# Three accumulating transfers of the output bias, issued in one place instead of three

## The chip, the cores and the metric

One Trainium2 chip, of which the kernel uses one core. The metric is the device time of one execution in microseconds (us), lower is better. The kernel before takes 362.69 us as the median of three runs (361.85 to 363.12).

## What is computed

Both halves of a transformer block on 2048 tokens of 512 numbers. The first is a mixture of four experts whose three weight matrices are one and the same context matrix of the expert; a token's number decides its expert. The second is a feed-forward net with quantised activations and ternary weights.

```
x = x + experts(layernorm(x))          # silu(h C^T) * (h C^T) then C, C = ctx[expert]
n = layernorm(x)
h = gelu(silu(quant(rmsnorm(n)) @ sign(w1).T + b1))      # 2048 wide
h = layernorm(h) * ln_g + ln_b
x = x + quant(rmsnorm(h)) @ sign(w2).T + b2
```

The bias b2 (512 numbers, the same for every token) is part of the last line. The kernel adds it to the rows of x in SBUF ahead of time, by transfers that accumulate.

## The kernel before

Tokens are sorted by expert and gathered into T = 16 slots of 128 rows (x_slots, 16 times 512 numbers per partition). UNITS = 19 units of expert work (a slot that holds two experts takes two units) run in a software pipeline of STEPS = 21 steps (0 to 20); in step i the unit i is at its first product, unit i-1 at its second, unit i-2 is added to x (L915), slot i+2 is normalised for the experts (L772, L403 to L407, L446), and slot j = i-5 is normalised and quantised for the feed-forward net: L921 and L926 statistics, L430 and L433 reciprocal root on POOL, L929 centring into q_row on DVE, which counts xc_ok up, L943 maximum, L959 to L967 the factor qmul, L442 the quantisation on POOL, then a transpose on PE and q1T. Each engine has its own program order; semaphores tie them together.

The steps also prepare the weights. In steps 11 to 18 POOL rounds two pieces of weight each (L454, 128 x 1024, in place), ACT takes their signs (L565), and SP transposes them by DMA into halves (weight_T, L346), piece after piece: 0 to 7 are w1, 8 to 15 are w2. SP's order at the end is: pieces 8 to 13; then, once all first products are done (mm1), ln_g is broadcast to 128 partitions (L361, 1 MB); piece 14; then, once all second products are done (mm2), ln_b in the same way (L364, 1 MB); piece 15.

The output bias is added by residual(m), m = 0 to 3: POOL waits until the slots 4m to 4m+3 have been centred (xc_ok), and issues one transfer of 1 MB that reads b2 and adds it to these four slots in SBUF (L420, L421). res_ok[m] counts its landing; output(t) on DVE (L1018) waits for res_ok[t // 4]. residual(0), (1) and (2) stand in the steps with j = 3, 7 and 11, which are steps 8, 12 and 16, between the subtraction of L446 and the rounding of L454. residual(3) follows the last step (L488).

After the steps DVE goes through centre(1, 1), evacuate_q(15), scale_shift(0, 0) and scale_shift(1, 1), and so on in pairs of tiles. centre(t, p) is L987 (the negative mean) and L992 (add it, times ln_g, into nrm[p]). nrm lies over the place from which pieces of w2 are transposed, and so for t < 2 it waits for wT_in[1][t]: t = 0 for the pieces 8 to 11, t = 1 for the pieces 12 to 15 (L990, L991). scale_shift is L999 and for t = 0 waits for ln_b (L998). centre(0, 0) stands within step 20.

Of the kernel before, what the change touches and what calls it, by code (L numbers as in the profile page):

```python
# [31 lines left out]
T = TOKENS // P  # L32
UNITS = T + E - 1
# [14 lines left out]
def build(nc, x, itok, ctx, w1, b1, ln_g, ln_b, w2, b2, out):  # L48
# [7 lines left out]
    with stack:  # L56
# [234 lines left out]
        def pieces_of(i, first):  # L291
            return (2 * (i - first), 2 * (i - first) + 1) if 0 <= i - first < PIECES else ()
# [4 lines left out]
        def slot(j):  # L297
            return 0 <= j < T
# [14 lines left out]
        def raw_piece(w, k):  # L313
            if w == 0:
                return w_raw[0][:, k * PIECE:(k + 1) * PIECE].rearrange("p (c d) -> p c d", d=D)
            return w_raw[1].rearrange("p (c f) -> p c f", f=F)[:, :, k * (F // PIECES):(k + 1) * (F // PIECES)]

        def apart(eng, *waits):
            for w, v in waits:
                after(eng, w, v)  # L320
            eng.nop(nofuse=True)
# [48 lines left out]
        def _(pool):  # L370
# [24 lines left out]
            def gather(j):  # L395
                nc.gpsimd.indirect_dma_start(  # L396
                    out=slot_x(j), out_offset=None, in_=x_rows,
                    in_offset=bass.IndirectOffsetOnAxis(ap=gidx[:, j:j + 1], axis=0),
                ).then_inc(x_first if j < 2 else x_head if j < HEAD else x_rest, 16)

            def rstd_one(j, p):
                apart(pool, (ln1_mv, j + 1))
                nc.gpsimd.tensor_scalar(ve1[:, p:p + 1], mv1[:, p, 1:2], EPS, None, ALU.add).then_inc(ln1_ve, 1)  # L403
                pool.wait_ge(ln1_ve, j + 1)
                nc.gpsimd.tensor_tensor(rstd1[:, p:p + 1], ve1[:, p:p + 1], neghalf[:, 0:1], ALU.pow).then_inc(ln1_rstd, 1)
                apart(pool, (ln1_rstd, j + 1))
                nc.gpsimd.tensor_scalar(nmr1[:, p:p + 1], mv1[:, p, 0:1], rstd1[:, p:p + 1], -1.0,  # L407
                                        ALU.mult, ALU.mult).then_inc(ln1_nmr, 1)
# [10 lines left out]
            def residual(m):  # L419
                pool.wait_ge(xc_ok, 4 * (m + 1))  # L420
                nc.gpsimd.dma_start(x_slots[:, 4 * m * D:4 * (m + 1) * D].rearrange("p (s d) -> p s d", d=D),  # L421
                                    b2.rearrange("(a c d) -> a c d", a=1, c=1).broadcast_to([P, 4, D]),
                                    accum_op=ALU.add).then_inc(res_ok[m], 16)

            def step(i):
                p = i % 2
                j = i - 5
                if slot(j):
                    apart(pool, (ln2_mv, j + 1))
                    nc.gpsimd.tensor_scalar(ve2[:, j % 2:j % 2 + 1], mv2[:, j % 2, 1:2], 1.0 + EPS, EPS * EPS,  # L430
                                            ALU.mult, ALU.add).then_inc(ln2_ve, 1)
                    pool.wait_ge(ln2_ve, j + 1)
                    nc.gpsimd.tensor_tensor(rq[:, j % 2:j % 2 + 1], ve2[:, j % 2:j % 2 + 1], neghalf[:, 0:1],  # L433
                                            ALU.pow).then_inc(rq_ok, 1)
                if slot(i + 2):
                    rstd_one(i + 2, p)
                for n in (HEAD + 2 * i, HEAD + 2 * i + 1):
                    if slot(n):
                        gather(n)
                if slot(j):  # L440
                    apart(pool, (qmul_ok, j + 1), (xc_ok, j + 1))
                    nc.gpsimd.tensor_scalar(q_row[:, j % 2, :], q_row[:, j % 2, :], qmul[:, j % 2:j % 2 + 1],  # L442
                                            MAGIC + HALF_BITS, ALU.mult, ALU.add).then_inc(row_q, 1)
                if slot(i + 2):
                    apart(pool, (h_ok, i + 3), (hhi_ok, i + 3))
                    nc.gpsimd.tensor_tensor(h_half[:, 1, :], h32[:, :], h_half[:, 0, :], ALU.subtract).then_inc(hlo_ok, 1)  # L446
                if slot(j) and j % 4 == 3 and j + 1 < T:
                    residual(j // 4)
                if i == ROUND0:
                    pool.wait_ge(winv_ok, 1)  # L450
                for n in pieces_of(i, ROUND0):
                    w, k = divmod(n, PIECES)
                    piece = raw_piece(w, k)
                    nc.gpsimd.tensor_scalar(piece, piece, winv[:, w:w + 1], MAGIC, ALU.mult, ALU.add).then_inc(rounded, 1)  # L454

            for i in range(STEPS):
                step(i)

            def norm3(t, p):
# [853 lines left out]
```

## Time and profile before

| what | value |
|---|---|
| median of three runs | 362.69 us (361.85 to 363.12) |
| the profiled execution | 362.93 us |
| its span from first to last instruction | 361.1 us |
| PE busy | 287.6 us, 80% |
| DVE busy | 300.3 us, 83% |
| ACT busy | 277.8 us, 77% |
| POOL busy | 212.1 us, 59% |
| POOL's DMA queue (q0) | 12.59 MB, 13.9% of the 16 DMA engines' span |
| SP's DMA queue (q1) | 18.94 MB, 18.6% |

PE is the matrix engine, DVE the vector engine, ACT the scalar engine, POOL GpSimd, SP the engine that only issues DMAs here. Busy shares are averages over the whole span; what bounds a stage is read from who waits for whom in it. L421 is line 421 of the kernel. In a timeline row the columns are the start in us, the duration in us, the engine, the line, the operation, what it writes and reads, the count of merged instructions, and in brackets the idle time of the engine ahead of it and who ended it.

### The profile page before, as it was taken

Reading aid. Unit: us, or ns where it says so; the run is one execution under the profiler, and the core shown is the slowest. Engines: PE = TensorE matmul, PEld = TensorE weight load, DVE = VectorE, ACT = ScalarE, POOL = GpSimd, SP = SyncE. Lnnn points to the kernel's source line nnn. Section 1 sums busy time; section 2 is a strip of 40 time slices with the busy share of each in tenths; the row PEclk is TensorE's granted clock in tenths of the full one; section 3 lists DMA queues with packets and bytes.
Section 4 is the critical chain, followed back from the end, with each engine's and each line's share of the span. In section 5 each row is a group of like instructions: output and inputs, shape, how many; then the busy total and the mean of one; then the engine's idle time right before and its main releaser. Section 6 shows DMA issues by size and latency. Waiting matters only on the chain.

```text
span 361.1 us, 6163 instructions
## 1 busy us (share of the span) xinstructions
PE 287.6 (80%) x1802; PEld 145.5 (40%) x1802; DVE 300.3 (83%) x509; ACT 277.8 (77%) x304; POOL 212.1 (59%) x264
## 2 busy tenths in 40 slices
PE   0237769979998997988992789979797979986483
PEld 0225445545554553444340243534343444433151
DVE  5769864569998988899739999999999999999951
ACT  3756674799987587656788869999999999999420
POOL 3462375636686788676616533657485676758362
PEclk9999989999999999999997869999999999999878
DMA  6916959300025039529955300100000000000011
GB/s 238 314 39 199 379 205 386 108 0 3 2 38 81 3 72 149 102 41 180 203 134 121 60 0 0 54 5 29 31 31 31 30 29 31 29 31 29 0 58 61
DMA packets 27151, 31.92 MB, mean 88 GB/s; under 512 B 18144, under 2 KB 18160, under 8 KB 26352
## 3 DMA queue, kind: packets, MB, share of 16 engines
q1 hardware_dynamic: 22448, 18.94, 18.6%
q0 software_dynamic: 4672, 12.59, 13.9%
q8 instruction: 17, 0.28, 0.3%
q14 instruction: 14, 0.11, 0.1%
HBM read 23.09 MB, written 4.19 MB: 76 GB/s over the span
## 4 chain that ended last, share of the span: by engine, by line
PE 44%; DVE 25%; issue 12%; POOL 9%; ACT 4%; DMA 4%; DVEq 1%; POOLq 0%; SPq 0%; ACTq 0%
PE ps L1127 16%; PE ps L1161 10%; PE ps L1238 8%; DVE pair_s L1003 5%; DVE stage L999 4%; PE ps L1091 2%; PE ps L1231 2%; DMA stage<-in_ctx_dram 2%; PE ps L1110 2%; PE ps L1166 2%; POOL stage L454 2%; POOL h_buf L446 2%; DMA out_dram<-ct,gidx 1%; DVE halves L792 1%; DVE q_row L929 1%
## 5 line engine op out<-in xcount | busy, mean ns | idle before, releaser
L1161 PE MATMUL ps<-halves,q1T 128*128 128x512 f16 x256 | 63.9, 395 | 14.6 <-issue 13.8
L1127 PE MATMUL ps<-ct,hT 128*128 x228 | 56.9, 387 | 4.8 <-issue 3.8
L1127 PE MATMUL ps<-ct,gT 128*128 x228 | 53.2, 383 | 2.6 <-ACT gT L585 1.9
L1238 PE MATMUL ps<-halves,stage 128*128 128x512 f16 x224 | 50.7, 379 | 1.2 <-DVE stage L982 1.2
L483 POOL DMA_INDIRECT out_dram<-ct,gidx x16 | 26.5, 1654 | 28.2 <-DVE ct L1023 26.0
L1161 PEld LDWEIGHTS ps<-halves,q1T 128*128 128x128 f16 x256 | 23.9, 100 | 46.6 <-issue 22.8
L992 DVE SCALAR_TENSOR_TENSOR stage<-stage,pair_s,hT 128x2048 f32<-128x2048 f32 x16 | 37.9, 2369 | 0.6
L999 DVE SCALAR_TENSOR_TENSOR stage<-stage,pair_s,ct 128x2048 f32<-128x2048 f32 x16 | 37.4, 2344 | 1.1 <-POOL pair_s L463 1.1
L628 ACT ACTIVATE ct<-stage,pair_s 128x2048 bf16<-128x2048 f32 x16 | 32.0, 2001 | 6.0 <-DVE pair_s L987 5.8
L570 ACT ACTIVATE stage<-ps,a 128x1024 f32<-128x1024 f32 x32 | 34.6, 1105 | 2.6 <-PE ps L1166 2.5
L1003 DVE TENSOR_REDUCE pair_s<-stage 128x1 f32<-128x2048 f32 x16 | 36.4, 2277 | 0.0
L635 ACT ACTIVATE ct<-stage 128x2048 bf16<-128x2048 f32 x16 | 30.6, 1910 | 5.6 <-DVE stage L999 5.6
L1127 PEld LDWEIGHTS ps<-ct,hT 128*128 x228 | 21.8, 99 | 28.5 <-issue 10.2
L1127 PEld LDWEIGHTS ps<-ct,gT 128*128 128x128 f16 x228 | 22.2, 99 | 26.6 <-issue 5.7
L585 ACT ACTIVATE gT<-ps 128x1024 f16<-128x1024 f16 x19 | 19.3, 1016 | 17.3 <-PE ps L1091 17.2
L473 POOL TENSOR_SCALAR stage<-stage,pair_s 128x2048 f32<-128x2048 f32 x14 | 27.7, 1977 | 6.9 <-DVE pair_s L1015 5.9
L1238 PEld LDWEIGHTS ps<-halves,stage 128*128 128x128 f16 x224 | 21.1, 98 | 26.2 <-DVE stage L982 1.7
L622 ACT ACTIVATE stage<-stage 128x2048 f32<-128x2048 f32 x16 | 30.5, 1906 | 0.1
L442 POOL TENSOR_SCALAR q_row<-q_row,qmul 128x512 f32<-128x512 f32 x16 | 15.7, 983 | 19.5 <-DVE qmul L967 19.5
L396 POOL DMA_INDIRECT x_slots<-in_x_dram,gidx x16 | 16.6, 1035 | 13.9 <-DVE gidx L721 9.0
L536 ACT ACTIVATE hT<-ps 128x1024 f16<-128x1024 f16 x16 | 16.3, 1020 | 9.7 <-PE ps L1091 9.7
L951 DVE SCALAR_TENSOR_TENSOR g<-ps,slot_c,silu 128x512 f32<-128x512 f32 x19 | 14.2, 749 | 10.1 <-ACT silu L590 9.9
(181 smaller groups left out, 598.1 us busy)
## 6 DMA issues: line engine op xcount, KB each, us to landing
stage<-in_L_ffn_w_dram SPq DMA_DIRECT2D x2, 4096.0 KB, 15.1
stage<-in_ctx_dram SPq DMA_DIRECT2D x4, 1024.0 KB, 9.1
x_slots<-in_L_ffn_b_dram POOLq DMA_DIRECT2D x4, 1024.0 KB, 9.8
hT<-in_L_ffn_ln_g_dram SPq DMA_DIRECT2D x1, 1024.0 KB, 6.3
ct<-in_L_ffn_ln_b_dram SPq DMA_DIRECT2D x1, 1024.0 KB, 5.4
x_slots<-in_x_dram,gidx POOLq DMA_INDIRECT x16, 3.8
out_dram<-ct,gidx POOLq DMA_INDIRECT x16, 4.1
halves<-stage SPq DMA_TRANSPOSE x14, 3.7
```

The costliest lines, as they stand in the source:

```text
L473: nc.gpsimd.tensor_scalar(q2[p], nrm[p], qmul2[:, p:p + 1], MAGIC + HALF_BITS, ALU.mult, ALU.add).then_inc(q2_ok, 1)
L483: nc.gpsimd.indirect_dma_start(out=out_rows, out_offset=bass.IndirectOffsetOnAxis(ap=gidx[:, t:t + 1], axis=0), in_=o_sb[p], in_offset=Non ...
L570: nc.scalar.activation(hid[p][:, part], ps_z[:, part], ACT.Silu, scale=a1[:, t:t + 1]).then_inc(act_ok, 1)
L622: nc.scalar.activation(hid[p], hid[p], ACT.Gelu, accum_out=hsum[:, p:p + 1]).then_inc(gelu_ok, 1)
L628: nc.scalar.activation(squares, hid[p], ACT.Square, bias=negmu[:, p:p + 1], accum_out=ssq[:, p:p + 1]).then_inc(ssq_ok, 1)
L635: nc.scalar.activation(squares, nrm[p], ACT.Square, accum_out=ssr[:, p:p + 1]).then_inc(ssr_ok, 1)
L992: nc.vector.scalar_tensor_tensor(nrm[p], hid[p], negmu[:, p:p + 1], g_bc, ALU.add, ALU.mult).then_inc(cen_ok, 1)
L999: nc.vector.scalar_tensor_tensor(nrm[p], nrm[p], rstd3[:, p:p + 1], b_bc, ALU.mult, ALU.add).then_inc(nrm_ok, 1)
L1003: nc.vector.tensor_reduce(am2[:, p:p + 1], nrm[p], AX.X, ALU.max, apply_absolute_value=True).then_inc(am2_ok, 1)
L1127: last = nc.tensor.matmul(dst, lhsT(a * KD + k), ct[:, bass.ds(off + (b * KD + k) * D, D)], start=(n == 0 and k == 0), stop=(n == 2 and k ...
L1161: nc.tensor.matmul(bank(n), q1T[:, t * D + k * P:t * D + (k + 1) * P], w1T[:, n * 4:(n + 1) * 4, k, :], start=(k == 0), stop=False)
L1238: last = nc.tensor.matmul(ps_o[p], q2T[p][:, k * P:(k + 1) * P], w2T[:, k, :], start=(k == 0), stop=(k == KF - 1))
```

## The change

The condition in the step that issues residual(0), (1) and (2) goes. The three are issued one after another ahead of step 20 (UNITS + 1), behind step 19. residual(3) stays where it was. What each of them waits for and moves is as before.

```
-                if slot(j) and j % 4 == 3 and j + 1 < T:
-                    residual(j // 4)
                 if i == ROUND0:
                     pool.wait_ge(winv_ok, 1)
...
             for i in range(STEPS):
+                if i == UNITS + 1:
+                    for m in range(T // 4 - 1):
+                        residual(m)
                 step(i)
```

## Rows read from the trace of the kernel before

**Rows 1.** The page, part 4: the chain's shares of the span, by engine.

```profile
PE 44%; DVE 25%; issue 12%; POOL 9%; ACT 4%; DMA 4%; DVEq 1%; POOLq 0%; SPq 0%; ACTq 0%
```

**Rows 2.** Chain in order of time, steps 12 to 14: start, us, what.

```profile
132.16 0.93 POOL x_slots L421
...
144.69 0.22 DVE amr L959
```

**Rows 3.** Timeline of SP: ln_b and the transpose of piece 15.

```profile
185.83 0.35 SPq L364 DMA_DIRECT2D ct<-in_L_ffn_ln_b_dram  x1
186.23 1.24 SPq L346 DMA_TRANSPOSE halves<-stage  x1
```

**Rows 4.** Issue to landing, transposes issued at 153.08, 135.89, 163.00, 164.91, 186.23.

```profile
halves<-stage SPq DMA_TRANSPOSE x1, 3.1
...
halves<-stage SPq DMA_TRANSPOSE x1, 9.1
...
halves<-stage SPq DMA_TRANSPOSE x1, 7.9
...
halves<-stage SPq DMA_TRANSPOSE x1, 6.9
...
halves<-stage SPq DMA_TRANSPOSE x1, 6.0
```

**Rows 5.** Timeline of DVE: centre(1, 1) and the two scale-shifts behind it.

```profile
192.82 2.60 DVE L992 SCALAR_TENSOR_TENSOR stage<-stage,pair_s,hT 128x2048 f32<-128x2048 f32 x1
...
196.15 2.35 DVE L999 SCALAR_TENSOR_TENSOR stage<-stage,pair_s,ct 128x2048 f32<-128x2048 f32 x1 [0.39 <-POOL pair_s L463]
199.22 2.35 DVE L999 SCALAR_TENSOR_TENSOR stage<-stage,pair_s,ct 128x2048 f32<-128x2048 f32 x1 [0.71 <-POOL pair_s L463]
```

**Rows 6.** Line 421, and the stretch 162.00 to 169.75 (last columns: clock, DMA, GB/s).

```profile
L421 POOL DMA_DIRECT2D x_slots<-in_L_ffn_b_dram x4: 1325/1356/1447, 104.0 to 193.2; - x4
...
DMA to landing us min/median/max: 9.6/9.8/10.5
...
162.00:169.75 7.75, 6.61 (x41) 3.14 (x39) 7.46 (x12) 4.58 (x6) 4.82 (x6) 1.00 1.09 158
```

**Rows 7.** Timeline of DVE: L929 beside the roundings of steps 15 and 16.

```profile
154.88 1.15 DVE L929 TENSOR_TENSOR q_row<-x_slots,mv 128x512 f32<-128x512 f32 x1
...
161.64 2.52 DVE L929 TENSOR_TENSOR q_row<-x_slots,mv 128x512 f32<-128x512 f32 x1
```

**Rows 8.** Timeline of POOL: roundings of steps 15 and 16, steps 19 and 20.

```profile
153.28 2.21 POOL L454 TENSOR_SCALAR stage<-stage,winv 128x1024 f32<-128x1024 f32 x2
...
160.01 1.35 POOL L421 DMA_DIRECT2D x_slots<-in_L_ffn_b_dram  x1
160.91 2.70 POOL L454 TENSOR_SCALAR stage<-stage,winv 128x1024 f32<-128x1024 f32 x2
...
179.25 0.69 POOL L442 TENSOR_SCALAR q_row<-q_row,qmul 128x512 f32<-128x512 f32 x1 [1.00 <-DVE qmul L967]
187.96 0.61 POOL L430 TENSOR_SCALAR ve<-mv 128x1 f32<-128x1 f32 x1 [8.01 <-DVE mv L926]
```

**Rows 9.** Timelines, steps 10 and 11; last, PE's waits, 100 to 175 (total, times, longest).

```profile
109.90 1.90 PE L1127 MATMUL ps<-ct,hT 128*128 x8 [1.29 <-issue]
...
113.94 0.75 DVE L951 SCALAR_TENSOR_TENSOR g<-ps,slot_c,silu 128x512 f32<-128x512 f32 x1 [0.85 <-ACT silu L590]
...
119.00 0.61 POOL L430 TENSOR_SCALAR ve<-mv 128x1 f32<-128x1 f32 x1 [1.05 <-DVE mv L926]
...
PE ps L1127 <- issue: 3.4, 4, 1.3
```

**Rows 10.** DMA queues, 135 to 140 us, then 162 to 168 (packets, MB, share).

```profile
q0 software_dynamic: 400, 0.82, 92.0%
...
q0 software_dynamic: 448, 0.92, 103.5%
q1 hardware_dynamic: 99, 0.01, 2.9%
```

## The prediction

> **What bounds the kernel now.** I read the page's chain first: PE 44%, DVE 25%, POOL 9% of a span of 361.1 us [rows 1]. That is an average over stages, and the change touches two of them, so I went through the chain in order of time, then through the timelines of POOL and DVE at steps 8 to 17 and 19 to 20, then through the DMA queues. The page's DMA line tells which bytes moved, not who waited for them, so the waits had to be read from the code beside the landings.
>
> In steps 11 to 14 the path runs along POOL, and one of the moved instructions lies on it: 0.93 us of L421 in step 12; it ends where L959 on DVE waits for POOL's root in step 14 [rows 2]. In steps 14 to 17 it runs along DVE. From step 18 it is PE, ACT and DVE in turn, and after the last step DVE: centring of tiles 0 and 1 (L992), scale and shift (L999), maxima.
>
> One condition there leaves no trace because it is met just in time. centre(1, 1) waits for wT_in[1][1], that is for the transposes of weight pieces 12 to 15. Piece 15 is issued at 186.23 and lands 6.0 us later, at 192.23 [rows 3, 4]; the L992 behind it starts at 192.82 [rows 5]. The slack is 0.59 us.
>
> **The change, part by part.** What goes from steps 8, 12 and 16 is an issue of 1.36 us on POOL and a transfer of 1 MB that lands 9.8 us later: 2.0 us until its packets begin, then some 7.7 us in which all 16 DMA engines are busy [rows 6].
>
> Step 12: POOL is the path, so the 0.93 us of the chain are gained [rows 2]. DVE, PE and ACT, which are next, stand in that stage behind POOL's reciprocal roots, so they move up with it.
>
> Step 16: without L421 the rounding pair of L454 starts 0.90 us earlier, where L421 stands now (160.01 against 160.91). That matters through DVE. The L929 that meets this pair took 2.52 us; the one that met the pair of step 15 took 1.15 us [rows 7]. In step 15 L929 began 1.60 us after the pair and came through just behind its end; in step 16 it began 0.73 us after the pair and was held until the end of both pieces [rows 7, 8]. With the earlier start it begins 1.63 us after the pair, as in step 15, so I take 2.52 - 1.15 = 1.37 us (bounds 0, if what held it was something else, and 1.37).
>
> Step 8: POOL itself loses nothing that counts. But PE stood 1.29 us with no releaser in step 10, while this transfer was in flight. Downstream only the smallest of the waits it caused can be won: 0.85 us on DVE (PE 1.29, POOL 1.05) [rows 9]. Bounds 0 and 0.85; I take 0.85, because PE has four gaps of this kind from 100 to 175 us, 3.4 us in all [rows 9], and the three that count (1.29, 1.09 and 0.82) lie within the three transfers.
>
> Sum of what is gained up to step 17: 0.93 + 1.37 + 0.85 = 3.15 us. The lower end is 0.9 us, with step 12 alone, and a little below it if an earlier L454 hits another DVE instruction. From here on "new clock" is the old time less 3.15 us.
>
> What is added stands in front of step 20: three issues back to back, some 4.1 us with 1.36 us each. POOL's last instruction of step 19 ends at 179.94 and its next one waited 8.01 us for DVE [rows 8]. The issues fit into that with 3.9 us to spare, so on POOL they cost nothing. They wait for nothing either: the centred rows that they need are the 12 of steps up to 16. If POOL had to hold the third issue until the first transfer is done, it would be some 3 us late for the row root of tile 15; who waits for that (q1 of tile 15, norm3 of tile 0) stands behind the wait of the next paragraph anyhow.
>
> **The transfers** are another matter. On the new clock the first is issued at 176.8, its packets begin at 178.8, and with 7.7 us each the three fill the DMA engines to 186.5, 194.2 and 201.9. The fourth, issued as before after step 20, comes right behind them. Into this fall ln_b, issued by SP at 185.83 - 3.15 = 182.7, and piece 15 at 183.1 [rows 3]. In the kernel before, this stretch was free of residuals and the two took 6.4 us from the issue of ln_b to the landing of piece 15.
>
> What a transfer of SP's queue does beside a residual is seen three times. Transposes that took 3.1 us on a free queue took 9.1, 7.9 and 6.9 us when a residual was in flight, and each landed after that residual's last packet [rows 4]. From 135 to 140 us the queue of POOL moved 400 packets and that of SP, with a transpose waiting from about 137.5, none; from 162 to 168 us it was 448 against 99, as many as the last small rows of b1 that stood ahead of the transposes [rows 10]. So SP's queue comes through when a residual runs out, with perhaps one turn in its middle.
>
> Now the sum. ln_b is ready at about 183.5 and goes when the first residual is through, 3 us later. Piece 15 stands behind ln_b in SP's queue. By then the second residual is in, and piece 15 goes after that one, 7.7 us more. It lands at 182.7 + 6.4 + 3 + 7.7 = 199.8. The ends for this landing are far apart: 189.1 (no hindrance) and 215.2 (behind all four). I take 199.8, one residual for each of the two transfers, as each of the three rows shows one residual waited out.
>
> DVE stands at L992 from 189.7 on the new clock to 199.8. Queued behind it on DVE are the q1 of tile 15, both scale-shifts, the maxima and the a1 of the second half; behind these wait ACT (silu of tile 3 needs the centring, mean_square the scale-shift) and PE (inverse_rows(1), first_half of tile 4). Nothing of the tail can run ahead. What is won back are the idle times of 0.39 and 0.71 us ahead of the two L999 [rows 5], as tile 0's and tile 1's root will be long there: 1.1 us.
>
> End: 199.8 - 192.8 - 1.1 = 5.9 us later than before. The profiled execution took 362.93 us (span 361.1), so 368.8; the median of the runs is 0.24 us below it, so **368.6 us**.
>
> The output tiles' wait for the residual itself (output(0), near 221 us) is met even with three queued: the first lands before 190.
>
> **A rule to weigh.** The Trainium skill, DMA: Bandwidth & Descriptors, section "Queues, rings and completion order", says that each DMA engine goes round the queues it has work for and hands over after a packet, typically 9 to 17 descriptors. [rows 10] agree with it only for the small rows of b1. By it a residual (528 packets, 33 per engine) would give way every 2.1 to 4.0 us, an estimate from that page and the 7.7 us; ln_b and piece 15 would wait one such turn each, and the end would be 362 to 366 us.
>
> **The rivals.**
> First, piece 15 comes in time. Its mechanism is the handing over between the two queues on each DMA engine: if it is quick, ln_b and piece 15 run at nearly their old pace and the 3.15 us of steps 8 to 17 stay won: 362.69 - 3.15 = 359.5 us, faster. The point from which it decides is a landing at 192.8 on the new clock (362.93 + 192.8 - 192.82 - 1.1 = 361.8), 3.7 us after the undisturbed 189.1. For it: the 99 packets that did get through in the middle of a residual [rows 10]. Against it: the three transposes that did not [rows 4].
>
> Second, equal sharing: the pair gets half of the engines, its 5.2 us of transfer take 10.4, piece 15 lands at 194.3 and the end is near 363.1 us; 362 to 365.
>
> Third, SP's queue starves until the backlog is gone. ln_b and piece 15 land behind the three (207.5) or the four (215.2): 376 or 384 us. For it: no transpose got through in the middle of a residual [rows 10].
>
> Fourth, the early gain isn't there (the stalls on PE and DVE have another cause) and the late wait is: 369 to 372 us.
>
> That the change doesn't do as it says is not open: the order on POOL is program order.
>
> **How the numbers follow.** Forecast with its own range of 365 to 374: 0.42. In time: 0.15. Equal sharing or short turns: 0.15. Starved: 0.22. No early gain: 0.06. A measurement of this kernel can tell about 0.3% (1.1 us) from no change. Faster by more than that: the first rival and the luckiest of the second, 0.17. Within it: 0.08, most of the second. Slower: 0.75. The range leaves out the first rival and the end of the third: 361 to 383 us.
>
> **What would show it.** Right: L929 of step 17 near 1.15 us and L430 of step 13 right behind L454, no L421 between; the start of the first L921 of step 20 about 3 us earlier; three L421 near 177 to 181; then DVE idle for some 10 us ahead of the second L992, with piece 15 landing at its start, and ln_b landing later than 5.4 us. Wrong: piece 15 landing within 7 us of its issue, DVE without that idle time, or an idle time of 20 us. The prediction would also be wrong if POOL's third issue were held up beyond 190 us, or if POOL were late for step 20.

## The result, and the profile after

The kernel after takes 371.81 us (median, 369.82 to 372.49) against 362.74 us before: a ratio of 1.0263, 95% interval 1.0229 to 1.0297, so it is 9.1 us slower. Its profiled execution took 369.82 us. Behind L454 every line number of before is one higher in it; that rounding itself is L452.

The page, its span, the chain's shares, the group of the centring and the issues of DMAs (KB each, us to landing):

```profile
span 368.1 us, 6163 instructions
...
PE 36%; DVE 25%; issue 14%; POOL 10%; DMA 7%; ACT 4%; DVEq 1%; POOLq 0%; SPq 0%; ACTq 0%
...
L993 DVE SCALAR_TENSOR_TENSOR stage<-stage,pair_s,hT 128x2048 f32<-128x2048 f32 x16 | 37.7, 2353 | 15.4 <-DMA halves<-stage 14.8
...
x_slots<-in_L_ffn_b_dram POOLq DMA_DIRECT2D x4, 1024.0 KB, 21.0
ct<-in_L_ffn_ln_b_dram SPq DMA_DIRECT2D x1, 1024.0 KB, 9.5
```

Against [rows 1] the share of DMA rises from 4% to 7%, and one group has a new wait: 14.8 us in one instruction, ended by the transposes into halves. The timelines of DVE, SP and POOL say where.

```profile
186.16 0.14 DVE L988 TENSOR_SCALAR pair_s<-pair_s 128x1 f32<-128x1 f32 x1
201.15 2.35 DVE L993 SCALAR_TENSOR_TENSOR stage<-stage,pair_s,hT 128x2048 f32<-128x2048 f32 x1 [14.85 <-DMA halves<-stage]
203.42 0.42 DVE L901 TENSOR_SCALAR q1T<-ps 128x512 f16<-128x512 f16 x1
203.75 4.61 DVE L1000 SCALAR_TENSOR_TENSOR stage<-stage,pair_s,ct 128x2048 f32<-128x2048 f32 x2
```

```profile
179.35 0.35 SPq L364 DMA_DIRECT2D ct<-in_L_ffn_ln_b_dram  x1
179.74 5.65 SPq L346 DMA_TRANSPOSE halves<-stage  x1
```

```profile
172.72 0.69 POOL L442 TENSOR_SCALAR q_row<-q_row,qmul 128x512 f32<-128x512 f32 x1 [1.01 <-DVE qmul L968]
173.36 4.08 POOL L421 DMA_DIRECT2D x_slots<-in_L_ffn_b_dram  x3
181.49 0.60 POOL L430 TENSOR_SCALAR ve<-mv 128x1 f32<-128x1 f32 x1 [4.04 <-DVE mv L927]
```

These answer to [rows 5], [rows 3] and [rows 8]. DVE stands 14.85 us ahead of the second centring. Piece 15, issued at 179.74, lands 21.3 us later (its issue in the DMA view of this stretch), at 201.04, and the centring starts 0.11 us behind. The idle times of 0.39 and 0.71 us ahead of the two scale-shifts are gone: both run in one piece. On POOL the three issues take 4.08 us, and POOL still waits 4.04 us for DVE behind them.

What was won earlier is read from the starts of the statistics on DVE, one per step. Those of steps 8 and 20, before and then after:

```profile
97.43 0.68 DVE L921 BATCH_NORM_STATS2 st<-x_slots 128x6 f32<-128x512 f32 x1
...
186.72 0.69 DVE L921 BATCH_NORM_STATS2 st<-x_slots 128x6 f32<-128x512 f32 x1
```

```profile
94.62 0.68 DVE L922 BATCH_NORM_STATS2 st<-x_slots 128x6 f32<-128x512 f32 x1
...
180.24 0.69 DVE L922 BATCH_NORM_STATS2 st<-x_slots 128x6 f32<-128x512 f32 x1
```

From step 8 to step 20 it took 89.29 us before and takes 85.62 us after: 3.67 us won. The 2.81 us that lie ahead of step 8 are none of the change's: in the profiles of the nine kernels of the experiments, which don't differ from these two up to there, the same mark lies between 96.6 and 97.5 us, so this profile of after is early. From that mark to the end of the span it is 273.5 us after and 263.7 us before, 9.8 us more, beside the 9.1 us of the medians. All that was won, and more, is spent in the one wait.

The DMA queues after (packets, MB, share), in three stretches: 179.3 to 184.3, 185 to 188, 189 to 200 us:

```profile
q0 software_dynamic: 279, 0.57, 110.0%
q1 hardware_dynamic: 20, 0.02, 1.5%
...
q1 hardware_dynamic: 112, 0.87, 71.9%
q0 software_dynamic: 104, 0.21, 37.8%
...
q0 software_dynamic: 959, 1.93, 94.7%
q1 hardware_dynamic: 959, 0.24, 17.4%
```

ln_b and piece 15 are issued at the start of the first stretch, and for 5 us next to nothing of theirs moves: of the 20 packets 18 are the last small ones of piece 14, which was issued at 171.10 and lands 11.8 us later, and two are ln_b's. POOL's queue starts slowly as well: its first issue is at 173.36, but only 7 of its packets begin up to 178.3 us, and 67 from 179 to 182 us. Then the two queues move the same number of packets: 112 to 104 while ln_b goes (8 KB each), 959 to 959 while piece 15 goes (256 bytes each, beside 2 KB of a residual). In the trace's single packets the turns can be followed: one of 256 bytes begins at 190.030, 190.215, 190.399 and 190.584 us, and one of 2 KB in each gap, at 190.058, 190.243 and 190.428 us. Alone on the engines, before, the transposes of piece 15 made their way at 1059 small packets in 1.6 us (the other 12 are the last of ln_b):

```profile
q1 hardware_dynamic: 1071, 0.36, 103.9%
```

(The kernel before, DMA queues, 190 to 191.6 us.) That is some 660 packets per us against 959 / 11 = 87.

### The profile page after: what moved, and what is told of

Read it like the earlier page. It is cut to its first block, busy times and chain, and to the rows that moved or that the text cites. A ratio compares the mean times of both kernels' runs of the same rounds, so it can differ in the third digit from the quotient of the medians.

```text
span 368.1 us, 6163 instructions
## 1 busy us (share of the span) xinstructions
PE 288.9 (78%) x1802; PEld 144.7 (39%) x1802; DVE 295.5 (80%) x509; ACT 277.7 (75%) x304; POOL 208.9 (57%) x264
## 4 chain that ended last, share of the span: by engine, by line
PE 36%; DVE 25%; issue 14%; POOL 10%; DMA 7%; ACT 4%; DVEq 1%; POOLq 0%; SPq 0%; ACTq 0%
PE ps L1128 11%; PE ps L1162 10%; PE ps L1239 8%; DMA halves<-stage 6%; DVE stage L1000 5%; DVE pair_s L1004 5%; PE ps L1232 2%; POOL stage L452 2%; PE ps L1167 2%; PE ps L1092 2%; POOL h_buf L446 2%; DVE st L773 1%; DMA out_dram<-ct,gidx 1%; POOL rq L433 1%; ACT ct L543 1%
## 5 line engine op out<-in xcount | busy, mean ns | idle before, releaser
L1162 PE MATMUL ps<-halves,q1T 128*128 128x512 f16 x256 | 65.4, 402 | 26.4 <-issue 13.3
L1128 PE MATMUL ps<-ct,gT 128*128 x228 | 52.4, 380 | 2.9 <-ACT gT L586 1.9
L1239 PE MATMUL ps<-halves,stage 128*128 128x512 f16 x224 | 52.5, 390 | 0.0
L993 DVE SCALAR_TENSOR_TENSOR stage<-stage,pair_s,hT 128x2048 f32<-128x2048 f32 x16 | 37.7, 2353 | 15.4 <-DMA halves<-stage 14.8
L1000 DVE SCALAR_TENSOR_TENSOR stage<-stage,pair_s,ct 128x2048 f32<-128x2048 f32 x16 | 37.3, 2344 | 0.0
L1239 PEld LDWEIGHTS ps<-halves,stage 128*128 128x128 f16 x224 | 21.7, 100 | 26.3 <-issue 4.1
L916 DVE SCALAR_TENSOR_TENSOR x_slots<-ps,slot_c,x_slots 128x512 f32 x19 | 14.2, 746 | 8.5 <-PE ps L1128 8.5
```

What stands on the lines that cost most here:

```text
L993: nc.vector.scalar_tensor_tensor(nrm[p], hid[p], negmu[:, p:p + 1], g_bc, ALU.add, ALU.mult).then_inc(cen_ok, 1)
L1000: nc.vector.scalar_tensor_tensor(nrm[p], nrm[p], rstd3[:, p:p + 1], b_bc, ALU.mult, ALU.add).then_inc(nrm_ok, 1)
L1128: last = nc.tensor.matmul(dst, lhsT(a * KD + k), ct[:, bass.ds(off + (b * KD + k) * D, D)], start=(n == 0 and k == 0), stop=(n == 2 and k ...
L1162: nc.tensor.matmul(bank(n), q1T[:, t * D + k * P:t * D + (k + 1) * P], w1T[:, n * 4:(n + 1) * 4, k, :], start=(k == 0), stop=False)
L1239: last = nc.tensor.matmul(ps_o[p], q2T[p][:, k * P:(k + 1) * P], w2T[:, k, :], start=(k == 0), stop=(k == KF - 1))
```

## The experiments

The theory after this reading: the three transfers' bytes, queued on the DMA engines when ln_b and piece 15 come, hold piece 15 up and nothing else does; POOL's issues are free; and the early gain is real. The rivals: POOL's three issues in a row, or ln_b's lateness, make the loss; or the early stretch gained nothing and the trace's 3.67 us are chance.

In the expectations the first statistics mark is called step 7; by the steps of the code it is step 8's.

### The transfers where nothing waits for them

Against the kernel after: the loop ahead of step 20 goes, and so does the call behind the steps; residual(0) comes behind quantise2(B, 1) of the first pair of tiles, the others behind norm3(B, 1) of the next three pairs:

```
+                if n in (1, 2, 3):
+                    residual({1: 1, 2: 2, 3: 3}[n])
...
-                if n:
+                if n == 0:
+                    residual(0)
+                else:
```

> None of the four transfers stands ahead of step 20 or near piece 15: residual(0) follows the two quantisations of the first pair of tiles, (1), (2) and (3) follow norm3 of pairs 1, 2 and 3, where POOL waits for DVE or ACT. Theory (the early steps give 3.7 us, and what costs is that ln_b and piece 15 share the DMA engines with the transfers): 362.7 - 3.7 = 359.0 us, 358 to 360, piece 15 lands 6 us after its issue and DVE has no wait for it. Rival (the early steps give little, and the changed kernel merely moved work to a worse place): 362 to 363 us.

Measured: 358.84 us against 362.35, ratio 0.9904 (0.9869 to 0.9938). Steps 8 to 20 take 85.69 us. ln_b lands after 5.4 us and piece 15 after 6.0 us. DVE's timeline:

```profile
188.36 2.60 DVE L993 SCALAR_TENSOR_TENSOR stage<-stage,pair_s,hT 128x2048 f32<-128x2048 f32 x1
...
191.67 2.35 DVE L1000 SCALAR_TENSOR_TENSOR stage<-stage,pair_s,ct 128x2048 f32<-128x2048 f32 x1 [0.38 <-POOL pair_s L461]
194.74 2.35 DVE L1000 SCALAR_TENSOR_TENSOR stage<-stage,pair_s,ct 128x2048 f32<-128x2048 f32 x1 [0.72 <-POOL pair_s L461]
```

The second centring waits for nothing, and the two idle times of [rows 5] are back. So the early gain is real and stays when the transfers don't meet SP's last two. This version beats both kernels.

### Piece 15 ahead of the wait

The kernel after, with SP's last transpose issued before SP waits for the second products and broadcasts ln_b (between the two lines):

```
+            weight_T(2 * PIECES - 1)
...
-            weight_T(2 * PIECES - 1)
```

> The changed kernel with one order changed on SP: piece 15 is transposed ahead of ln_b, as soon as its signs are there (near 173 us), so it is through before the packets of the first residual begin. The three transfers stay ahead of step 20. Theory (the wait of DVE hangs on piece 15 alone): the 14.9 us of idle time go, ln_b may still land 4 us late and that is hidden: 359 to 361 us. Rival (ln_b, or POOL being late for step 20, is as late as piece 15): 366 to 372 us.

Measured: 358.84 us, ratio 0.9910 (0.9877 to 0.9943). The timelines of SP and then DVE:

```profile
181.62 0.35 SPq L365 DMA_DIRECT2D ct<-in_L_ffn_ln_b_dram  x1
```

```profile
188.61 2.60 DVE L993 SCALAR_TENSOR_TENSOR stage<-stage,pair_s,hT 128x2048 f32<-128x2048 f32 x1
...
191.95 2.35 DVE L1000 SCALAR_TENSOR_TENSOR stage<-stage,pair_s,ct 128x2048 f32<-128x2048 f32 x1 [0.41 <-POOL pair_s L464]
```

All three transfers still stand in front of step 20, and ln_b still lands late (9.1 us), at 190.7; its reader L1000 waits 0.41 us, as before, for POOL. Only piece 15 is out of their way, and the whole loss is gone: 371.81 - 358.84 = 13.0 us, beside the 14.85 - 1.1 = 13.75 us that the trace of after gives (the 1.1 us are the two idle times of [rows 5], which are back). Neither the issues nor ln_b cost anything.

### One of the three in front of step 20

The kernel after with residual(0) alone ahead of step 20; residual(3) stays behind the steps, and (1) and (2) go between the pairs of tiles. The first part of the edit:

```
                 if i == UNITS + 1:
-                    for m in range(T // 4 - 1):
-                        residual(m)
+                    residual(0)
```

> Only residual(0) stays ahead of step 20; (3) follows the steps as before, (1) follows the quantisations of the first pair of tiles, (2) norm3 of the second. Theory (packets of the two queues alternate one for one while there is a backlog, so piece 15 is slow only as long as the backlog lasts): residual(0) is over near 183 us, ln_b and piece 15 then run free, piece 15 lands 7 to 10 us after its issue; 359.5 to 362 us. Rival (each residual costs the same share of the 14.9 us, 5 us): near 364 us.

Measured: 361.25 us, ratio 0.9967 (0.9938 to 0.9996). ln_b lands after 8.0 us, piece 15 after 8.9. DVE:

```profile
191.35 2.35 DVE L996 SCALAR_TENSOR_TENSOR stage<-stage,pair_s,hT 128x2048 f32<-128x2048 f32 x1 [2.40 <-DMA halves<-stage]
193.96 4.60 DVE L1003 SCALAR_TENSOR_TENSOR stage<-stage,pair_s,ct 128x2048 f32<-128x2048 f32 x2
```

One transfer in the way costs 2.40 us of waiting, and the second and third the other 12.45 us of the 14.85. The first had nearly run out when SP's queue had its first turn: from 182 to 185 us 176 packets of POOL's queue moved and none of SP's.

### The three late transfers made small

The kernel after, with the three cut to 16 of 128 partitions; the bias is left out of 112 rows of twelve slots.

```
+                n = P if m == T // 4 - 1 else 16
+                nc.gpsimd.dma_start(x_slots[0:n, 4 * m * D:4 * (m + 1) * D].rearrange("p (s d) -> p s d", d=D),
+                                    b2.rearrange("(a c d) -> a c d", a=1, c=1).broadcast_to([n, 4, D]),
...
```

> The changed kernel with the three transfers cut to 16 of 128 partitions, so that the bias is left out of the other 112 rows of twelve slots; POOL still issues three transfers ahead of step 20, the DMA engines get an eighth of the packets. Theory (the bytes on the DMA engines cost, not POOL's issues): no wait of DVE for piece 15, 358.5 to 360.5 us. Rival (POOL's three issues make it late): 366 to 372 us, as the changed kernel.

Measured: 358.18 us, ratio 0.9884 (0.9842 to 0.9926); ln_b lands after 5.5 us, piece 15 after 6.2, and no centring waits. POOL:

```profile
175.98 2.64 POOL L422 DMA_DIRECT2D x_slots<-in_L_ffn_b_dram  x3
```

Three issues at the same place, 2.64 us in all, without the bytes: no loss. What costs is the traffic.

### The three early transfers made small

The kernel before with the same cut, at the old places; the bias is left out of the same rows.

> The kernel before with its first three transfers at their old places, but cut to 16 of 128 partitions (so the bias stays out of 112 rows of twelve slots). Splits the early gain: POOL's issue stays, the traffic goes. Theory: the cost of step 8 is traffic (PE's gaps of the kind issue, four of 3.4 us from 100 to 175 us, go, about 1.0 us is won between steps 8 and 11), the cost of steps 12 and 16 is POOL's issue of 1.36 us (stays): some 361.4 us, 1 us under the kernel before. Rival 1, all three costs are traffic: steps 7 to 20 take 85.6 us as in the kernel after, 358.7 us. Rival 2, all three are POOL's issue: 89.3 us, no change.

Measured: 361.19 us against 362.20, ratio 0.9968 (0.9938 to 0.9998). Starts of the statistics, in differences (us), for this kernel and the three that follow:

| kernel | steps 9 to 11 | 13 to 14 | 17 to 18 | 8 to 20 |
|---|---|---|---|---|
| before | 13.90 | 8.64 | 8.73 | 89.29 |
| small, early | 12.92 | 7.97 | 8.24 | 87.24 |
| step 8's moved | 12.91 | 8.63 | 8.88 | 88.42 |
| step 12's moved | 13.90 | 7.22 | 8.87 | 88.05 |
| step 16's moved | 13.96 | 8.52 | 7.41 | 87.92 |
| after | 12.90 | 7.22 | 7.39 | 85.62 |

PE's waits from 100 to 175 us, this kernel and then the kernel after (total, times, longest), against 3.4 us in four in [rows 9]:

```profile
PE ps L1128 <- issue: 0.9, 3, 0.4
```

```profile
PE ps L1128 <- issue: 0.2, 1, 0.2
```

POOL's issue and DVE's centring beside it, in two timelines:

```profile
130.25 0.84 POOL L422 DMA_DIRECT2D x_slots<-in_L_ffn_b_dram  x1
...
157.62 0.86 POOL L422 DMA_DIRECT2D x_slots<-in_L_ffn_b_dram  x1
```

```profile
131.22 2.68 DVE L930 TENSOR_TENSOR q_row<-x_slots,mv 128x512 f32<-128x512 f32 x1
...
159.25 2.03 DVE L930 TENSOR_TENSOR q_row<-x_slots,mv 128x512 f32<-128x512 f32 x1
```

Without the bytes, PE's gaps shrink and steps 9 to 11 take what they take in the kernel after: the cost of step 8 was the transfer in flight. In steps 12 and 16 over half of the cost stays (8.64 - 7.22 = 1.42 falls to 0.75 us, and 8.73 - 7.39 = 1.34 to 0.85), and so does the long centring (2.68 and 2.03 us): that goes with POOL's issue, shorter here (0.84 and 0.86 us, against 1.36 of a whole one [rows 6]). Neither of the two rivals of this run holds.

### One transfer moved at a time

Three kernels: before, with the one transfer taken out of its step and issued behind quantise2 of the first pair (here step 8's; in the others j != 7 with residual(1), j != 11 with residual(2)):

```
-                if slot(j) and j % 4 == 3 and j + 1 < T:
+                if slot(j) and j % 4 == 3 and j != 3 and j + 1 < T:
...
-                if n:
+                if n == 0:
+                    residual(0)
+                else:
```

> The kernel before with residual(0) alone taken out of step 8 and issued behind the quantisation of the first pair of tiles, where nothing waits for it. Prediction's term for step 8: 0.85 us won, with bounds 0 and 0.85; the trace of after gave some 1.0 us. So about 361.4 to 361.5 us against 362.35; the statistics of step 11 come 1.0 us earlier after step 7, steps 12 and 16 cost as before. Rival: step 8 costs nothing by itself and the gain comes in step 12: no change.

> The same for residual(1), out of step 12. Prediction's term: 0.93 us won, the trace of after gave 1.3 to 1.4 us: 361.0 to 361.4 us, L430 of step 13 right behind the rounding. Rival: what was won at step 12 in the kernel after was the consequence of step 8 (the order of POOL and DVE shifted), then alone it brings nothing.

> The same for residual(2), out of step 16. Prediction's term: 1.37 us won, all of it in one L929 on DVE that meets POOL's rounding pair (2.52 us falls to 1.15 us): 361.0 us. Rival: L929 stays above 2 us, as something else held it, and the time doesn't change.

Measured by the marks of the table: 0.87, 1.24 and 1.37 us won from step 8 to 20, each in its own stage, in sum 3.48 of the 3.67. The centring on DVE that meets POOL's rounding of steps 12 and 16, first with step 12's moved, then with step 16's:

```profile
132.42 0.73 DVE L931 TENSOR_TENSOR q_row<-x_slots,mv 128x512 f32<-128x512 f32 x1
...
159.74 2.54 DVE L931 TENSOR_TENSOR q_row<-x_slots,mv 128x512 f32<-128x512 f32 x1
```

```profile
133.16 3.18 DVE L931 TENSOR_TENSOR q_row<-x_slots,mv 128x512 f32<-128x512 f32 x1
...
161.71 1.15 DVE L931 TENSOR_TENSOR q_row<-x_slots,mv 128x512 f32<-128x512 f32 x1
```

It is the issue's own step each time: 3.18 us falls to 0.73, 2.54 to 1.15. How far into the pair of roundings the centring begins does not decide this. In the kernel after, with no issue in the steps, one begins 0.47 us into its pair:

```profile
135.98 2.64 POOL L452 TENSOR_SCALAR stage<-stage,winv 128x1024 f32<-128x1024 f32 x2
```

```profile
136.45 1.19 DVE L930 TENSOR_TENSOR q_row<-x_slots,mv 128x512 f32<-128x512 f32 x1
```

It is through in 1.19 us, where one that began 0.73 us into a pair behind an issue took 2.52 us [rows 7, 8], and one at 0.98 us, behind a small issue, 2.03 us (the pair from 158.27). In all these profiles a centring that begins in the first piece of a pair is held to the end of the second where an issue stands directly ahead of the pair, and nowhere else. Why is not shown.

The times say less: 361.84, 361.73 and 361.67 us against 362.20, ratios 1.0003 (0.9984 to 1.0022), 0.9980 (0.9956 to 1.0005) and 0.9984 (0.9965 to 1.0004). Gains of 0.87, 1.24 and 1.37 us would be 0.9976, 0.9966 and 0.9962; the first lies below its interval, and the third just does. All three times are 0.3 to 0.7 us above what was expected. Part of what one transfer wins seems to be lost later in these three. From the start of the second centring to the end of the span it is 168.53, 169.85 and 168.98 us, against 168.28 before; but 169.14 in the version with the transfers between the pairs, which does win 3.5 us. One profile each can't settle this; it stays open.

### Twice as many packets of half the size

The kernel after, with each of the three issued as two halves of 256 columns, 1 KB packets in place of 2 KB; output(t) of these twelve slots waits for 32 in place of 16:

```
+                slots = x_slots[:, 4 * m * D:4 * (m + 1) * D].rearrange("p (s d) -> p s d", d=D)
+                W = D if m == T // 4 - 1 else D // 2
+                for c in range(0, D, W):
+                    nc.gpsimd.dma_start(slots[:, :, c:c + W],
+                                        b2[c:c + W].rearrange("(a c d) -> a c d", a=1, c=1).broadcast_to([P, 4, W]),
...
```

> The kernel after, with each of the three transfers issued as two halves of 256 columns: the same bytes, packets of 1 KB in place of 2 KB, so twice as many; POOL issues six times, some 8 us, which its wait in front of step 20's root still takes nearly whole. Theory, the queues change turns packet for packet: the 1040 packets of piece 15 pass beside 1040 packets of half the size, its transfer falls from 12 us to 6 to 8 us, it lands some 15 to 17 us after its issue in place of 21.3, DVE's wait ahead of the second centring falls from 14.85 us to 9 to 11 us, and the kernel takes 366 to 368 us. Rival 1, the queues share by bytes or by time, or piece 15 waits for the backlog: landing near 21 us, 371 to 372 us. Rival 2, packets of 1 KB accumulate at the same pace in packets, so the backlog doubles: slower than after, over 374 us.

Measured: 367.91 us against 362.00, ratio 1.0173 (1.0126 to 1.0219). DVE, then the landings, then the queues from 193 to 198 us:

```profile
198.87 2.35 DVE L996 SCALAR_TENSOR_TENSOR stage<-stage,pair_s,hT 128x2048 f32<-128x2048 f32 x1 [10.46 <-DMA halves<-stage]
```

```profile
ct<-in_L_ffn_ln_b_dram SPq DMA_DIRECT2D x1, 1024.0 KB, 10.2
...
halves<-stage SPq DMA_TRANSPOSE x1, 16.9
...
q0 software_dynamic: 748, 0.75, 92.8%
q1 hardware_dynamic: 745, 0.19, 29.5%
```

The same bytes in smaller packets, and piece 15 loses 4.4 us less: it lands 7.1 us behind ln_b (181.85 + 16.9 - 181.45 - 10.2) in place of 12.2 in the kernel after (201.04 - 179.35 - 9.5). The packets go one to one again, at 149 per us in place of 87. A sharing by bytes, or a wait for the whole backlog, would have left the landing about where it was. One thing differs beside the size: POOL takes 7.95 us for its six issues, in place of 4.08 us for three.

## Why the prediction was right, and where it was off

**The bound and the cover that was named.** Right: the condition that left no trace before, met with 0.59 us to spare, is the one that decides. With piece 15 out of the way nothing is lost.

**Step 12, 0.93 us.** It gave 1.24 us alone. POOL was the path, but the centring that met the rounding behind the issue was held too, 3.18 us in place of 0.73, which the prediction saw for step 16 only.

**Step 16, 1.37 us.** It gave 1.37 us alone, at the place named: the centring takes 1.15 us with the issue gone. The reason given is not the one: a start 0.73 us into the pair was to be too early, and 1.60 us late enough, but with no issue ahead a start at 0.47 us was through in 1.19 us. The number came out because the issue, which holds the centring, is what the change takes away.

**Step 8, 0.85 us.** It gave 0.87 us alone, and the run with small transfers shows the cause: the traffic in flight, which PE's gaps go with. POOL's issue there, still 0.96 us long, costs nothing in steps 9 to 11. Why PE stands while such a transfer runs is not shown.

**The early sum, 3.15 us**: 3.67 measured, so 0.52 too low, most of it step 12.

**POOL's three issues at no cost, 4.1 us**: 4.08 measured, with 4.04 us to spare. The third issue was not held.

**The landing of piece 15.** This is the term that was mis-sized: "one residual for each of the two transfers", 3 us for ln_b and 7.7 us for piece 15, 17.1 us from the issue of ln_b to the landing. It took 21.7 us (201.04 - 179.35), by other steps: about 5.1 us until the first turn, 4.4 us for ln_b, 12.2 us for piece 15. Neither of the two waited for a residual to end: ln_b landed at 188.85, ahead of the first residual (173.36 + 15.9 = 189.3), and piece 15 ahead of the third (near 202.4). They took turns with the backlog, and piece 15 with its many small packets paid most. The backlog's start was off too: 2.0 us from POOL's first issue to its first packets in the sum, 4.9 us in the trace (178.3 - 173.36), with ln_g and piece 14 of SP's queue in flight. The three landings of [rows 4] could not tell waiting from taking turns: with some 5 us to the first turn, most of a lone residual of 7.7 us is through before the other queue moves at all, and so each landed behind its last packet. [rows 10] fit that too: 400 packets against none. With three residuals in a row the difference comes out.

The Trainium skill, DMA: Bandwidth & Descriptors, section "Queues, rings and completion order", has each engine go round its queues and hand over after a packet of typically 9 to 17 descriptors. The trace agrees that the queues take turns, but where single packets can be followed they changed after each one, and the numbers are equal (959 to 959, and 748 to 745 at half the size). The 362 to 366 us that were worked out from that page were too low for another reason: they give piece 15 one turn. It has 1024 packets of 256 bytes, 64 on each of 16 engines, and so would need four to eight turns of 9 to 17; with as many of the residual's packets in between, at 7.7 / 33 = 0.23 us each, that is some 15 us, an estimate from that page's round and these rows, whatever the length of a turn. It took 12.2 us.

**The sum.** From the start of step 20's statistics piece 15 was to land 199.8 - 183.57 = 16.2 us later (183.57 being 186.72 - 3.15); it landed 20.8 us later, 4.6 us late. Less the 0.5 us more that was won early, that makes 4.1 us; the median is 3.2 us above the 368.6 forecast, and the last microsecond is within what the ends of a run vary by (168.1 to 169.9 us from the second centring on, in the versions where it waits for nothing). The 1.1 us of idle time were won back as worked out.

**The rivals.** In time: no, except where piece 15 was moved. Equal sharing by time: no; from 189 to 200 us the one queue's packets took 94.7% and the other's 17.4%, and halving the packets changed the landing. Starved until the backlog is gone: no; ln_b landed ahead of even the first residual, and piece 15 at 201.0, ahead of the third at 202.4, while the fourth ran to about 207. That it came so near the end of the third follows from one for one: its 1024 packets took as many turns as two residuals have packets. No early gain: no.

## What to carry to other kernels

Before transfers are gathered in one place, look for the transfer of another queue that comes in just then, above all one with small packets: beside a backlog it is slowed by the count of its packets, not by its bytes. A semaphore wait that is met by half a microsecond shows no idle time in the profile; list the waits of the code beside the landings and note each one's slack. A gain at the old place and a loss at the new one are separate questions: here both were real, and putting the same transfers where nothing else was in flight kept the first without the second.

## What the runs showed of the hardware that was not expected

A transfer newly issued on SP's queue beside three queued transfers of POOL's stands for 4 to 5 us before its first packets; with nothing in flight, in the kernel before, ln_b's began 1.0 us behind the issue. With piece 15 out of the way ln_b, issued at 181.62, has none up to 185.9 us (181.6 to 185.9):

```profile
q0 software_dynamic: 327, 0.65, 108.9%
```

With the halves ln_b, issued at 181.45, has none from 184 to 185 us and 18 from 186 to 187:

```profile
q0 software_dynamic: 119, 0.12, 89.8%
...
q0 software_dynamic: 110, 0.11, 70.4%
q1 hardware_dynamic: 18, 0.15, 37.3%
```

It goes the other way round as well: in the kernel after POOL's first residual, issued while SP's ln_g and piece 14 were in flight, stood 4.9 us in place of 2.0 [rows 6]. What holds the newcomer is not shown. After that the two queues move the same number of packets, whatever their size: 112 of 8 KB to 104 of 2 KB, 959 of 256 bytes to 959 of 2 KB, 745 of 256 bytes to 748 of 1 KB. And an issue of a broadcast on POOL has a cost that goes with its partitions: some 1.36 us with 128, 0.84 to 0.96 with 16.
